# Layer norms at four stage changes of a decoder kernel, taken by halves of the tokens

## The chip, the cores and the metric

The kernel runs on one core of a Trainium2 chip. The metric is device time in microseconds, the median of several executions. Its engines are TensorE (PE, products; PEld its weight loads), VectorE (DVE), ScalarE (ACT), GpSimd (POOL) and SyncE (SP, which issues the DMAs). They run side by side, each takes its own instructions in order, and they meet at semaphores.

## The reference

Six sublayers, each with its layer norm ahead of it and its result added to x. There are 16 sequences of 56 tokens with 128 features.

```python
x = x + _L0_attn_ref(_layernorm(x), ...)
x = x + _L0_xattn_ref(_layernorm(x), ctx_1024, ...)          # 16 heads, 1500 keys
x = x + _L0_ffn_ref(_layernorm(x), ...)                      # 8 experts, best 2
x = x + _L1_attn_ref(_layernorm(x), ...)                     # rotary, causal
x = x + _L1_xattn_ref(ctx_1024, ctx_1024, _layernorm(x), ...)
x = x + _L1_ffn_ref(_layernorm(x), ...)
```

```python
def _layernorm(x, axis=-1, eps=1e-05):
    m = jnp.mean(x, axis=axis, keepdims=True)
    v = jnp.var(x, axis=axis, keepdims=True)
    return (x - m) / jnp.sqrt(v + eps)
```

## The kernel before

Two sequences, each padded to 64 slots, make a tile of 128 tokens; there are 8 tiles, and half 0 is tiles 0 to 3, half 1 tiles 4 to 7. `X` holds the stream with tokens on the partitions. Products need the features on the partitions, so a stage change is a chain over five engines:

- PE turns the last stage's result to token-major in PSUM (`transpose` of `YT`, or a projection), and DVE adds it to `X` (`add_to_x`, L920).
- DVE takes the statistics of a half (`bn_stats` L893, `bn_aggr` L897), adds eps (`variance`, L886); POOL takes the power -1/2 (`rsqrt`, L476); DVE normalises tile by tile (L911). `layer_norm` does add and statistics of half 0, then of half 1, then normalises half 0, then half 1.
- PE turns the normalised tiles (`transpose_tokens`, L1318) into two banks, ACT copies a bank a half to `HT` (`to_d_major`), and PE begins the next stage's products. While it waits, PE runs products that nobody reads (`keep_warm`, L1311).

The order is that in which each engine's block is written; nothing reorders it, and a wait holds all that stands behind it on that engine. The four stage changes that are touched, with the products that follow:

1. First self attention to large cross attention: 32 products with `G_sb` (L1533), alternating half 0 and half 1, copied to `qs0` by ACT (half 0, L710) and DVE (half 1, L1026). DVE also computes a low part of the first context there (`context_lo`), once ACT has made the high part.
2. Large cross attention to experts: `weigh_rest` ends the last sequence, `spread_sums` and `norm_out` scale it, 32 products with `WVO` (L1549) sum the heads of both halves, DVE adds bias and gate (L1085). After the norm stand the router's 16 narrow products (`router0`, L1564, two records each) and the first expert product (L1580). A product of fp32 operands makes two records in the trace.
3. Experts to second self attention: DVE adds the last expert (L1146), and after the norm PE makes 8 products with `wrot` (L1629) that DVE turns into keys and queries (L1159, L1163): keys of both halves, then queries. PE's first scores (L1334) wait for all queries.
4. Second self attention to second cross attention: products with `wqxT` (L1648), a DVE pass (`qp`, L1174), products with `wkx` (L1651), a DVE pass (`qx`, L1178), and the first scores (L1657), which wait for both halves.

In changes 1 and 4 DVE also scales the attention's last pair (`normalise(PAIRS - 1)`, L951) between the two halves, since the projection of half 1 needs it.

## Time and profile before

| | us |
|---|---|
| median of three runs | 1048.11 (1046.72 to 1049.96) |
| the profiled execution, its own time | 1046.24 |
| its span, first to last instruction | 1044.4 |
| PE busy | 981.7 (94%) |
| DVE, ACT, POOL busy | 748.3, 627.9, 342.8 |
| mean granted clock of PE | 0.986 |

The trace is one execution. Times in it count from the span's start; 1.8 us of the execution lie outside the span. The granted clock is a share of full speed: 1.00 is 2.4 GHz, 0.50 is 1.2 GHz. The start of an instruction in the timeline, and what ended the idle time before it, tell which wait came last.

### The profile page before, as it was taken

The numbers are of one execution on the slowest core, as the hardware profiler recorded it, in microseconds if no ns is written. First come the engines' busy times: TensorE is split into PE (matmuls) and PEld (weight loads), VectorE is DVE, ScalarE is ACT, GpSimd is POOL, SyncE is SP. The second block draws the span as 40 slices with busy tenths as digits, with TensorE's granted clock in tenths as the row PEclk, the third lists the DMA queues.
The fourth block names the chain that finished last, engine by engine and source line by source line (L and its number), as shares of the span: only waits on it lengthen the run. The fifth ranks groups of instructions, "written<-read, shape, count | busy, mean of one in ns | idle before, by whom it ended". The sixth has DMA issues, their size and how long they took to land.

```text
span 1044.4 us, 18968 instructions
## 1 busy us (share of the span) xinstructions
PE 981.7 (94%) x6498; PEld 815.8 (78%) x6498; DVE 748.3 (72%) x1724; ACT 627.9 (60%) x1408; POOL 342.8 (33%) x310
## 2 busy tenths in 40 slices
PE   6887899999999999999999999999999987889987
PEld 4564888988988988988988988988489974557746
DVE  4944877877878878878878878875076666844487
ACT  3534766766766766766766766764057763535464
POOL 7203224334234233233233243240046624610041
PEclk9999999999999999999999999999989998999999
DMA  5001011011011001001001001000183712059000
GB/s 145 3 31 40 20 39 51 29 36 53 29 33 55 29 32 57 29 31 58 29 29 59 29 29 59 29 1 1 41 238 115 202 49 72 3 192 280 2 1 19
DMA packets 25583, 59.49 MB, mean 57 GB/s; under 512 B 2980, under 2 KB 16292, under 8 KB 25540
## 3 DMA queue, kind: packets, MB, share of 16 engines
q1 hardware_dynamic: 25540, 58.91, 17.9%
q8 instruction: 28, 0.46, 0.2%
q14 instruction: 15, 0.12, 0.0%
HBM read 58.44 MB, written 0.46 MB: 56 GB/s over the span
## 4 chain that ended last, share of the span: by engine, by line
PE 76%; DVE 12%; issue 3%; ACT 3%; POOL 3%; SPq 1%; DMA 1%; DVEq 0%; POOLq 0%; ACTq 0%
PE psum L1450 13%; PE psum L1442 7%; PE psum L1458 7%; PE psum L1460 6%; PE psum L1459 6%; PE psum L1444 6%; PE psum L1443 6%; DVE work L1032 3%; PE psum L1533 2%; PE psum L1549 2%; PE psum L1657 2%; PE psum L1677 2%; DVE pTB_lo L1048 2%; PE psum L1580 1%; PE psum L1581 1%
## 5 line engine op out<-in xcount | busy, mean ns | idle before, releaser
L1032 DVE TENSOR_REDUCE work<-psum 128x1 f32<-128x500 f32 x336 | 224.7, 676 | 102.3 <-PE psum L1444 102.3
L731 ACT ACTIVATE work<-psum,work 128x500 f32<-128x500 f32 x336 | 223.2, 679 | 46.2 <-DVE work L1034 46.2
L1450 PEld LDWEIGHTS psum<-ident_sb,work 128*125 128x125 f32 x1344 | 193.0, 186 | 22.6
L1450 PE MATMUL psum<-ident_sb,work 128*125 128x128 f32 x1344 | 196.0, 272 | 0.0
L1442 PE MATMUL psum<-cT_hi,q_hi 128*128 128x500 f32 x336 | 152.3, 453 | 10.8 <-ACT work L731 8.5
L738 ACT ACTIVATE pTB_hi<-psum 125x512 fp32r<-125x512 f32 x192 | 111.4, 599 | 79.2 <-PE psum L1450 76.8
L1444 PE MATMUL psum<-cT_hi,q_lo 128*128 128x500 f32 x336 | 130.4, 388 | 0.0
L1443 PE MATMUL psum<-cT_lo,q_hi 128*128 128x500 f32 x336 | 130.0, 387 | 0.0
L738 ACT ACTIVATE pTA_hi<-psum 125x512 fp32r<-125x512 f32 x144 | 86.3, 599 | 70.8 <-PE psum L1450 69.4
L1048 DVE TENSOR_TENSOR pTB_lo<-psum,pTB_hi 125x512 fp32r<-125x512 f32 x192 | 119.8, 680 | 5.0 <-ACT pTB_hi L738 5.0
L517 POOL CAST cn_hi<-craw 125x768 fp32r<-125x768 f32 x32 | 26.4, 825 | 221.4 <-PE psum L1460 120.1
L1048 DVE TENSOR_TENSOR pTA_lo<-psum,pTA_hi 125x512 fp32r<-125x512 f32 x144 | 89.6, 678 | 0.0
L1442 PEld LDWEIGHTS psum<-cT_hi,q_hi 128*128 128x128 f32 x336 | 63.4, 189 | 24.7 <-ACT work L731 10.4
L1458 PE MATMUL psum<-pTB_hi,cn_hi 125*128 125x512 f32 x192 | 79.4, 413 | 1.7 <-DVE pTB_lo L1048 1.7
L1460 PE MATMUL psum<-pTB_hi,cn_lo 125*128 125x512 f32 x192 | 75.5, 393 | 0.0
L1459 PE MATMUL psum<-pTB_lo,cn_hi 125*128 125x512 f32 x192 | 74.9, 390 | 0.0
L527 POOL CAST q_hi<-qs 128x128 fp32r (+1 forms) x30 | 16.8, 559 | 172.4 <-PE psum L1444 172.4
L1444 PEld LDWEIGHTS psum<-cT_hi,q_lo 128*128 128x128 f32 x336 | 63.1, 188 | 13.0
L731 ACT ACTIVATION_READ_ACCUMULATOR work<-psum,work 128x1 f32 x336 | 69.5, 207 | 0.0
L1458 PE MATMUL psum<-pTA_hi,cn_hi 125*128 125x384 f32 x192 | 68.7, 358 | 0.0
L1443 PEld LDWEIGHTS psum<-cT_lo,q_hi 128*128 128x128 f32 x336 | 64.2, 191 | 2.5
L1460 PE MATMUL psum<-pTA_hi,cn_lo 125*128 125x384 f32 x192 | 64.8, 338 | 0.0
(262 smaller groups left out, 1879.3 us busy)
## 6 DMA issues: line engine op xcount, KB each, us to landing
craw<-ctx_in SPq DMA_DIRECT2D x16, 750.0 KB
ctraw<-ctxT_in SPq DMA_DIRECT2D x16, 750.0 KB, 4.1
ect<-ctxT_in SPq DMA_DIRECT2D x16, 750.0 KB, 6.1
ecr<-ctx_in SPq DMA_DIRECT2D x16, 672.0 KB
w1s<-w_in SPq DMA_DIRECT2D x8, 256.0 KB, 3.8
w2s<-w_in SPq DMA_DIRECT2D x8, 256.0 KB, 3.4
ecr<-ctx_in SPq DMA_DIRECT2D x16, 78.0 KB
fw_sb<-fw_in SPq DMA_DIRECT2D x2, 512.0 KB, 5.1
```

Of the source, the lines that this page charges most:

```text
L517: G.tensor_copy(cn_hi[:, j, :], craw0[:, j, :]).then_inc(cn_hi_ready, 1)
L731: A.activation(prow[t % 2][:, c * CW:(c + 1) * CW], bank[c][:, 0:CW], ACT.Exp, bias=nmax[:, t % 2:t % 2 + 1], accum_out=csum[:, t, c:c + 1 ...
L738: A.activation(pT_hi[g][:, CB * c:CB * (c + 1), w:w + P], bank[3 + c][0:KW, :].rearrange("p (j q) -> p j q", j=CB), ACT.Copy).then_inc(pT_ ...
L1032: V.reduce_max(cmax[:, t % 2, c:c + 1], bank[c][:, 0:CW], AX.X).then_inc(chunk_max, 1)
L1048: V.tensor_tensor(pT_lo[g][:, j, w:w + P], bank[3 + c][0:KW, :].rearrange("p (j q) -> p j q", j=CB), pT_hi[g][:, j, w:w + P].bitcast(F32), ...
L1442: T.matmul(o, q_hi[:, q], cT_hi[:, k], start=True, stop=False)
L1443: T.matmul(o, q_hi[:, q], cT_lo[:, k], start=False, stop=False)
L1444: T.matmul(o, q_lo[:, q], cT_hi[:, k], start=False, stop=True).then_inc(s_psum, 1)
L1450: ins = T.transpose(bank[3 + c][0:KW, j * P:(j + 1) * P], prow[t % 2][:, (CB * c + j) * KW:(CB * c + j + 1) * KW], ident[:])
L1458: T.matmul(o, cn_hi[:, j, :], pT_hi[g][:, j, :], start=(j == 0), stop=False)
L1459: T.matmul(o, cn_hi[:, j, :], pT_lo[g][:, j, :], start=False, stop=False)
L1460: ins = T.matmul(o, cn_lo[:, j, :], pT_hi[g][:, j, :], start=False, stop=(j == KB - 1))
```

## The change

A new `layer_norm_by_half` does everything for half 0 (add, statistics, a filler, normalise) and then everything for half 1, in place of `layer_norm` at the four changes. The next stage's instructions are split to suit:

- Change 1: PE turns half 0, makes four products of half 0 (`Q_LEAD`), turns half 1, then makes four of half 1, then alternates (`Q_ORDER`). ACT copies the four results between its two turns (`some_queries`). 11 warm products in place of 15.
- Change 2: PE sums the heads of half 0 before `weigh_rest`, its turn back stands after `spread_sums`, half 1's sum follows (with the turn of the normalised half 0 ahead of its last three products). POOL's power of half 0 moves ahead of the wait for both sums. 16 warm products in place of 20, in bank 4.
- Change 3: the add of the last expert is taken by halves too; the rotary products come as half 0's four, then half 1's four; 11 warm products are put in behind both turns back.
- Change 4: half 0 goes through both products before half 1 is turned; DVE's pass `qp` of half 0 is the filler of half 1's norm. 11 warm products in place of 15.

```diff
+            def layer_norm_by_half(dst, update, fill, kind=0):
+                for h in range(2):
+                    tiles = range(HALF_TILES * h, HALF_TILES * (h + 1))
+                    update(h)
...
+                    fill(h)
+                    norms[0] += 1
+                    dve.wait_ge(ln_rstd, norms[0])
+                    for t in tiles:
+                        V.tensor_scalar(dst[:, t, :], X[:, t, :], mv[:, t, 0:1], rstd[:, PAIRS * kind + t:PAIRS * kind + t + 1],
+                                        ALU.subtract, ALU.mult).then_inc(ln_out, 1)
...
-            layer_norm(X, (ZN,), (1,), msa_update, lambda: context_lo(0))
+            layer_norm_by_half(ZN, msa_update, lambda h: context_lo(0) if h else last_pair(), 1)
...
+            def experts_update(h):
                 dve.wait_ge(down_scaled, 2 * E0 - 1 + h)
                 dve.wait_ge(down_added, 2 * (E0 - 3) + h + 1)
                 V.tensor_tensor(halves(YT, h), halves(YT, h), ytmp[h], ALU.add).then_inc(down_added, 1)
+                add_experts(h)
...
+            def fill(h):
+                if h == 0:
+                    last_pair()
+                    clear_pads()
+                else:
+                    query(0)
+            layer_norm_by_half(Z, msa_update, fill)
+            folded_query(0)
+            query(1)
+            folded_query(1)
...
+            to_d_major(col_at["x_ln_g"], col_at["x_ln_b"], between=some_queries)
...
-            keep_warm(15)
-            transpose_tokens(ZN, 0, 3, zT_psum)
-            pe.wait_ge(zT_ready, 4)
+            keep_warm(11)
+            transpose_tokens(ZN, 0, 3, zT_psum, 0)
             pe.wait_ge(g_ready, 4)
-            for n in range(2 * HEADS):
+            for k, n in enumerate(Q_ORDER):
+                if k == 0:
+                    pe.wait_ge(zT_ready, 3)
+                if k == Q_LEAD:
+                    transpose_tokens(ZN, 0, 3, zT_psum, 1)
+                    pe.wait_ge(zT_ready, 4)
...
+            sum_heads(0, range(HEADS))
             for part in range(PARTS):
                 weigh_rest(BATCH, part)
             spread_sums(0, BATCH)
             spread_sums(1, BATCH)
+            turn_back(0, (2, 3), y_ready, 1)
             pe.wait_ge(oA_norm, BATCH)
             pe.wait_ge(oB_norm, BATCH)
+            sum_heads(1, range(HEADS - 3))
+            transpose_tokens(Z, 0, 4, zT_psum, 0)
+            sum_heads(1, range(HEADS - 3, HEADS))
+            turn_back(1, (2, 3), y_ready, 2)
+            keep_warm(16, 4)
+            transpose_tokens(Z, 0, 4, zT_psum, 1)
```

The order in which PE works at change 3 (L1620 turns the experts' sum back, L1318 turns normalised tokens, L1629 makes rotary products, L1334 the first scores). Before:

```order
L1620 MATMUL psum<-ident_sb,work 128x128 [waits down_added]
L1620 MATMUL psum<-ident_sb,work 128x128 x3
...
L1318 MATMUL psum<-ident_sb,work 128x128 [waits ln_out]
...
L1629 MATMUL psum<-work,wrot_sb 128x448 [waits late_loaded,zT_ready]
L1629 MATMUL psum<-work,wrot_sb 128x448 x7
L1636 MATMUL psum<-wv_sb,twiced 112x32 [waits q1_ready,twice_ready]
L1636 MATMUL psum<-wv_sb,twiced 112x32 x7
L1334 MATMUL psum<-kxd,qTd 64x448 [waits heads_spread1,q1_ready]
```

Now (the same work stands on L1611, L1377, L1692, L1699 and L1393):

```order
L1611 MATMUL psum<-ident_sb,work 128x128 [waits down_added]
L1611 MATMUL psum<-ident_sb,work 128x128 x3
L1370 MATMUL psum<-ident_sb 128x128 x11
L1377 MATMUL psum<-ident_sb,work 128x128 [waits ln_out]
L1377 MATMUL psum<-ident_sb,work 128x128 x3
L1692 MATMUL psum<-work,wrot_sb 128x448 [waits zT_ready]
L1692 MATMUL psum<-work,wrot_sb 128x448 x3
L1377 MATMUL psum<-ident_sb,work 128x128 [waits ln_out]
L1377 MATMUL psum<-ident_sb,work 128x128 x3
L1692 MATMUL psum<-work,wrot_sb 128x448 [waits zT_ready]
L1692 MATMUL psum<-work,wrot_sb 128x448 x3
```

The warm products and the second pair of turn and products are new places; the warm products stand behind half 1's turn back.

The order in which DVE works at change 3. Before:

```order
L1146 TENSOR_TENSOR work<-work,WVO 128x8x56 [waits down_added,down_scaled] x2
L920 TENSOR_TENSOR X<-X,psum 128x512 [waits back_psum]
...
L886 TENSOR_SCALAR vare<-mv 128x4 [waits dve_chain]
L920 TENSOR_TENSOR X<-X,psum 128x512 [waits back_psum]
...
L886 TENSOR_SCALAR vare<-mv 128x4 [waits dve_chain]
L911 TENSOR_SCALAR work<-X,mv,rstd 128x128 [waits ln_rstd]
```

Now (the add of the last expert is L1193, the add to the stream L959, the normalising L917):

```order
L1193 TENSOR_TENSOR work<-work,WVO 128x8x56 [waits down_added,down_scaled]
L959 TENSOR_TENSOR X<-X,psum 128x512 [waits back_psum]
...
L911 TENSOR_SCALAR vare<-mv 128x4 [waits dve_chain]
L1196 MEMSET qTd 128x16x8
L917 TENSOR_SCALAR work<-X,mv,rstd 128x128 [waits ln_rstd,dve_chain]
L917 TENSOR_SCALAR work<-X,mv,rstd 128x128 x3
L1193 TENSOR_TENSOR work<-work,WVO 128x8x56 [waits down_added,down_scaled]
L959 TENSOR_TENSOR X<-X,psum 128x512 [waits back_psum]
```

Half 1's expert add, on which PE's second turn back waits, now stands behind the normalising of half 0.

The order in which PE works at the end of the large cross attention, change 2. Before:

```order
L1460 MATMUL psum<-pTB_hi,cn_lo 128x512
L1472 MATMUL psum<-ident_sb,work 128x128 [waits row_recip,oA_raw]
...
L1472 MATMUL psum<-ident_sb,work 128x128 [waits late_sums,oB_raw]
...
L1549 MATMUL psum<-qs,WVO 128x448 [waits oB_norm,oA_norm]
L1549 MATMUL psum<-qs,WVO 128x448 x31
```

Now (spread sums L1531, head sums L1604, turn back L1611, turn of tokens L1377):

```order
L1604 MATMUL psum<-qs,WVO 128x448 x16
L1517 MATMUL psum<-pTB_hi,cn_hi 128x512 [waits pT_lo_ready]
...
L1531 MATMUL psum<-ident_sb,work 128x128 [waits late_sums,oB_raw]
...
L1611 MATMUL psum<-ident_sb,work 128x128 [waits y_ready]
...
L1604 MATMUL psum<-qs,WVO 128x448 [waits oB_norm,oA_norm]
L1604 MATMUL psum<-qs,WVO 128x448 x12
L1377 MATMUL psum<-ident_sb,work 128x128 [waits ln_out]
...
L1604 MATMUL psum<-qs,WVO 128x448 x3
```

Sixteen of the 32 sums stand ahead of the weighing and of its wait.

## Rows read from the trace of the kernel before

**Rows 1.** Busy time by stretch: us, PE, PEld, DVE, ACT, POOL, PEclk, DMA.

```profile
90.00:719.00 629.00, 618.91 (x3561) 546.56 (x3562) 502.63 (x1065) 433.50 (x1037) 209.50 (x203) 1.00 0.10 37
...
857.00:878.50 21.50, 14.12 (x51) 7.97 (x50) 15.84 (x45) 3.83 (x6) 7.03 (x5) 0.76 0.46 143
```

**Rows 2.** Timeline, fourth change: start, us, engine, line, operation, count, [idle before].

```profile
915.35 3.51 PE L1311 MATMUL psum<-ident_sb 128*128 128x128 f32 x30
...
917.93 2.15 DVE L911 TENSOR_SCALAR work<-X,mv,rstd 128x128 f32<-128x128 f32 x8
...
920.13 0.66 PE L1318 MATMUL psum<-ident_sb,work 128*128 128x128 f32 x4 [0.37 <-DVE work L911]
...
921.47 1.77 PE L1648 MATMUL psum<-work,wqxT_sb 128*128 128x448 f32 x4 [0.69 <-ACT work L638]
...
922.53 1.44 DVE L1174 TENSOR_SCALAR qp<-psum,cols_sb 128x448 f32<-128x448 f32 x2 [2.46 <-PE psum L1648]
...
925.76 1.48 PE L1657 MATMUL psum<-ect,qx 128*64 128x500 f32 x6 [0.72 <-DVE qx L1178]
```

**Rows 3.** Timeline, third change.

```profile
857.67 1.15 DVE L1146 TENSOR_TENSOR work<-work,WVO 128x448 f32<-128x448 f32 x2
...
861.39 1.02 POOL L476 TENSOR_TENSOR rstd<-vare,neghalf 128x4 f32<-128x4 f32 x1 [7.77 <-DVE vare L886]
...
867.49 8.87 PE L1629 MATMUL psum<-work,wrot_sb 128*128 128x448 f32 x16 [0.69 <-ACT work L638]
...
875.97 0.62 DVE L1163 TENSOR_TENSOR qTd<-shd,psum 128x448 f32<-128x448 f32 x1
...
877.82 0.62 DVE L1163 TENSOR_TENSOR qTd<-shd,psum 128x448 f32<-128x448 f32 x1
...
878.49 0.98 PE L1334 MATMUL psum<-kxd,qTd 64*64 64x448 f32 x8
```

**Rows 4.** Stretches of one microsecond, columns as in the first group: the granted clock.

```profile
57.00:58.00 1.00, 1.00 (x14) 1.00 (x12) 0.93 (x8) 1.00 (x2) 0.00 (x0) 0.50 0.77 318
...
60.00:61.00 1.00, 1.00 (x9) 1.00 (x9) 0.84 (x2) 1.00 (x3) 0.00 (x0) 0.82 0.00 0
...
766.00:767.00 1.00, 1.00 (x12) 1.00 (x10) 0.62 (x1) 0.83 (x2) 0.92 (x2) 0.96 0.73 257
...
862.00:863.00 1.00, 0.00 (x0) 0.00 (x0) 0.96 (x7) 0.00 (x0) 0.41 (x1) 0.74 1.15 432
...
872.00:873.00 1.00, 1.00 (x3) 0.53 (x2) 0.85 (x2) 0.00 (x0) 0.69 (x1) 0.64 0.00 0
```

**Rows 5.** Timeline, first change.

```profile
58.44 4.52 PE L1311 MATMUL psum<-ident_sb 128*128 128x128 f32 x30
...
63.43 1.45 ACT L643 ACTIVATE work<-psum,cols_sb 128x512 f32<-128x512 f32 x2 [2.29 <-PE psum L1318]
...
65.99 0.54 ACT L710 ACTIVATE qs<-psum 128x448 f32<-128x448 f32 x1 [1.11 <-PE psum L1533]
...
66.74 0.62 DVE L1026 COPY qs<-psum 128x448 f32<-128x448 f32 x1 [3.85 <-PE psum L1533]
```

**Rows 6.** Timeline, end of the large cross attention.

```profile
722.30 0.50 PE L1458 MATMUL psum<-pTB_hi,cn_hi 125*128 125x512 f32 x1 [1.73 <-DVE pTB_lo L1048]
...
730.64 0.49 PE L1472 MATMUL psum<-ident_sb,work 128*128 128x128 f32 x3
...
733.01 24.29 PE L1549 MATMUL psum<-qs,WVO 128*128 128x448 f32 x64 [0.87 <-DVE qs L1059]
```

**Rows 7.** Timeline, second change.

```profile
758.83 0.69 DVE L920 TENSOR_TENSOR X<-X,psum 128x512 f32<-128x512 f32 x1 [0.63 <-PE psum L1554]
...
761.12 1.01 POOL L476 TENSOR_TENSOR rstd<-vare,neghalf 128x4 f32<-128x4 f32 x1 [1.79 <-DVE vare L886]
...
765.48 0.66 PE L1318 MATMUL psum<-ident_sb,work 128*128 128x128 f32 x4 [0.59 <-DVE work L911]
...
768.49 0.72 PE L1580 MATMUL psum<-z_hi,w1h 128*128 128x448 f32 x1
```

More of the change, by code:

```diff
@@ L52, in build @@
     KV1 = 4
+    Q_LEAD = 4
+    Q_ORDER = [2 * h for h in range(Q_LEAD)] + [2 * h + 1 for h in range(Q_LEAD)] + list(range(2 * Q_LEAD, 2 * HEADS))
     WVO_BANKS = (6, 0, 7, 1)
@@ L55, in build @@
     F_BANKS = (2, 3, 4, 5)
+    ROT_BANKS = (2, 3, 6, 7, 4, 5, 0, 1)
     QP_BANKS, QX_BANKS = (5, 6), (7, 2)
@@ L1142, in _ @@
                     scale_expert((g - LAG) // FC)
-            for h in range(2):
+            add_experts = add_to_x((4, 5), back_psum, (5, 6))
+            def experts_update(h):
                 dve.wait_ge(down_scaled, 2 * E0 - 1 + h)
@@ L1162, in _, with query @@
                     dve.wait_ge(dve_chain, chain[0])
-                    V.tensor_tensor(dst[:, HALF * h:HALF * (h + 1), 0:SEQ], turned, half_bank((2 + m) % 8), ALU.subtract).then_inc(ready, 1)
-            msa_update = attention(1, True, (7, 8), lambda part: None, abias, afold)
+                    V.tensor_tensor(dst[:, HALF * h:HALF * (h + 1), 0:SEQ], turned, half_bank(ROT_BANKS[m]), ALU.subtract).then_inc(ready, 1)
+            msa_update, last_pair = attention(1, True, (7, 8), lambda part: None, abias, afold)
             def clear_pads():
                 link(V.memset(qx[:, :, SEQ:SLOT], 0.0))
-            layer_norm(X, (Z,), update=msa_update, between=clear_pads)
-            for h in range(2):
+            def query(h):
                 dve.wait_ge(qp_psum, h + 1)
@@ L1306, in _, with keep_warm, transpose_tokens @@
             norms = [0]
-            def keep_warm(products):
+            def keep_warm(products, b=0):
                 for _ in range(products):
-                    T.matmul(bank[0][:, 0:P], ident[:], ident[:], start=True, stop=True)
-            def transpose_tokens(src, to, count, done):
-                for t in range(PAIRS):
+                    T.matmul(bank[b][:, 0:P], ident[:], ident[:], start=True, stop=True)
+            def transpose_tokens(src, to, count, done, h=None):
+                for t in range(PAIRS) if h is None else range(HALF_TILES * h, HALF_TILES * (h + 1)):
                     if t % 4 == 0:
@@ L1539, in _, with sum_heads, turn_back @@
             cross(BATCH - 1, False, True)
+            def sum_heads(g, heads):
+                for h in heads:
+                    ins = T.matmul(half_bank(g), WVO[:, h, :], qs0[:, HALF * g:HALF * (g + 1), h, :], start=(h == 0), stop=(h == HEADS - 1))
+                    if h == HEADS - 1:
+                        ins.then_inc(y_psum, 1)
+            def turn_back(h, banks, ready, count):
+                pe.wait_ge(ready, count)
+                for t in range(HALF_TILES * h, HALF_TILES * (h + 1)):
+                    ins = T.transpose(bank[banks[h]][:, (t % 4) * P:(t % 4 + 1) * P], tile(YT, t), ident[:])
+                ins.then_inc(back_psum, 1)
+            sum_heads(0, range(HEADS))
             for part in range(PARTS):
```

112 lines of the change are left out of this document (60 added, 52 removed).

## The prediction

> **What bounds the kernel now.** I read the busy time by stretch first. Between 90 and 719 us, the large cross attention, PE works 618.91 of 629.00 us [rows 1]; nothing in it is edited, so that stretch only shifts. The stage changes are otherwise: PE works 14.12 of 21.50 us at the third, at a granted clock of 0.76 [rows 1], and each is one chain PE, DVE, POOL, DVE, PE, ACT, PE. So I read the timeline there, and for each change ask one thing: when does the instruction start on which the next stage hangs? That stage then shifts by the same amount. I take the changes from the plainest to the richest, and give each as a shift in us, minus for earlier.
>
> **Change 4.** What waits last is the first scores at 925.76 [rows 2]. The reader is to see three prices. Warm products cost 3.51 us for 30 records, 0.117 each. From a half's turn (920.13) to the first product (921.47) are 1.34 us. From that product to DVE's pass (922.53) are 1.06 us [rows 2]. Normalising 8 tiles takes 2.15 us, so a half takes 1.1 [rows 2].
>
> Now: 22 warm records from 915.35 end at 917.92, and half 0 (normalised by 916.3, as its power is ready before the last pair is done) is turned at once. Product 919.26, `qp` of half 0 920.32 to 921.03 (half of 1.44), PE's second product 921.06. But `qp` of half 0 is DVE's filler: DVE waits there for PE, and half 1's normalise is queued behind it though its power is ready some 1.4 us sooner. It runs 921.03 to 922.13. PE waits for it, turns half 1 at 922.17, then product 923.51, `qp` 924.57, second product 925.31, copy 926.37, 0.7 long, scores 927.1. Before, both halves went through each step together. The warm products saved (8 records, 0.9 us) and the earlier half 0 are given back, since half 1 now starts a whole round trip later: **+1.3 us**. Bounds: +1.0 if DVE takes up each step 0.1 sooner; +3.3 if the clock falls here (the slower rival). POOL's bias add, 2.35 us behind half 1's normalise, moves with it and has nothing behind it for 60 us.
>
> **Change 3.** What waits last is the first scores at 878.49, just behind the last query pass at 877.82 [rows 3]. Before, DVE added the last expert for both halves in 1.15 us [rows 3] while PE turned, and half 1's statistics ran while POOL took half 0's power. Now PE's second turn back waits for half 1's expert add, which stands on DVE behind the normalise of half 0. Queued behind that wait on PE are the 11 warm products, half 0's turn and half 0's rotary products, and so ACT's copies and DVE's rotary passes.
>
> Step by step: POOL's power of half 0 stands at 861.39 for 1.02 [rows 3], as before. Normalise 862.45 to 863.55; expert add, 0.57, to 864.13; turn back from 864.2. PE has then been idle since its first turn back ended near 859, so its clock is low (0.50 is 1.2 GHz, 1.00 is 2.4): before, it fell between 862 and 863 after such a gap and came back near 872.6, when PE had worked without a gap from 867.49 [rows 3, 4], 5.1 us. At low clock a turn back of four takes 0.9 (8 x 0.117), so the warm products start at 865.1, and a record takes 0.234. With work from 864.2 I take full clock at 869.3, the same 5.1 us later; by then 18 of 22 records are done, and the end is 869.8. Half 1 is normalised by then (add 865.4, 2.3 us to its power, 1.0, 1.1: 869.8). Half 0's products start 869.8 + 1.34 = 871.15. Four take 3.0, half 1 is turned at 874.15, its products start at 875.5. Three DVE passes make the keys or queries of a half, 1.85 us from one group to the next (875.97 to 877.82 [rows 3]). Half 1's keys start 1.06 behind their product, at 876.6, and their third pass at 878.0; the queries' third pass starts at 879.85 and ends at 880.5, against 878.44: **+2.0 us**. The rotary products themselves got faster, 3.0 for four against 8.87 for eight [rows 3], and that is in the sum. Bounds: the clock comes back as soon as at change 1 (fallen at 57, back within 60 to 61 [rows 4]): +1.1; it stays low through the warm products and half 0's products: +3.7. POOL's first key copies and ACT's doubled tokens end before PE wants them in either case.
>
> **Change 1.** Before, PE's 30 warm records took 4.52 us from 58.44, part of it at half clock (0.50 between 57 and 58, back between 60 and 61 [rows 4, 5]), and the 32 products began at 64.93, ACT's two copies (1.45 together) being the last link [rows 5]. Now 8 records less at full clock save 0.9, and only one copy stands ahead: warm products end 62.02, turn 0.64, copy 0.73, products from 63.44, 1.5 us sooner. Then it is given back. A product takes 0.75 (24.29 us for 32 in the like stage at 733 [rows 6]). Four of half 0 alone use two banks, so the third waits 0.15 for ACT's copy (ACT starts 1.06 after a product and takes 0.54 [rows 5]). ACT must copy all four ahead of its second turn, and PE waits on that turn: fourth product 65.86, its copy to 67.46, turn to 68.2, next product 68.25 where 66.44 would have been gapless. Half 1's first four wait once for DVE's copy (0.62 [rows 5]), 0.2. 1.8 + 0.2 against 1.5: **+0.5 us**. Bounds: had PE had full clock from the start, the warm products would end near 60.2 and ACT be free at 61.1, and the new kernel would start near 61.5 where the old waits for half 1 in any case: -0.9; above, +0.7.
>
> **Change 2.** Here a real wait is filled. PE stood 1.73 us ahead of 722.30 [rows 6]. Sixteen half-0 sums need no wait (bank 0 is free, sequences 0 to 7 were scaled long ago), so they run 720.57 to 732.57. Weighing takes 8.34 (722.30 to 730.64), the way to the second sums 2.37 (to 733.01) [rows 6]: 743.3. Thirteen sums, a turn of four tiles (0.45), three sums: end 755.75 against 757.0, **-1.25**. Moved along: the weight loads that SP issues behind the end of the weighing leave some 10 us later, at 741, and POOL wants them after 756. POOL's power of half 0 now stands ahead of the wait for the sums, but its statistics are ready near 746, so nothing is held.
>
> Half 0 is normalised under those sums. Only half 1 is left behind them: gate pass 0.74, turn back 0.7, add; from add to power 2.29 (758.83 to 761.12), power 1.01 [rows 7], normalise 1.1. Its turn is at 762.05 against 765.48 [rows 7]: another **-2.15**. From there to the first expert product were 3.01 us (768.49 [rows 7]), with the router at a clock that fell behind 766 [rows 4]. Now half 0's router part runs while ACT copies half 1: 2.1 at full clock, about 3.0 if it falls as before: -0.9 to 0, taken -0.5. Sum **-3.9 us**. Bounds: -3.3 and -4.8 (with full clock through the first expert products DVE's gate chain, now the limit, gains a little more). The experts behind it are bound by PE and shift whole.
>
> A rule of the Trainium skill, "TensorE: Matmul & The Clock Gate", Part 4 (PE-mode transpose), speaks against this change: a transpose doesn't count as busy for the clock as a product does, and from the end of the warm products on change 4 is transposes and short products. By the rule the clock falls there and the sum is about 1050.0, without it 1048.0. The row that bears on it is the fall behind 766, after two turns and the first narrow router products [rows 4]; it agrees, though gaps stand there too.
>
> **The rivals.**
>
> - *Forecast: what change 2 wins, 3, 4 and 1 give back.* +1.3 + 2.0 + 0.5 - 3.9 = -0.1 us on the profiled execution's 1046.24, 1046.1. That execution lies 1.87 under the median, so 1048.0 on the median's footing. In changes 3 and 4 the change doesn't do what its words say, as the waits above show.
> - *Faster: the clock is kind.* Full clock at change 1 (-0.9) and after 2 (-4.8), early return at 3 (+1.1), +1.3 at 4: -3.3, 1044.8. For it: where the clock falls isn't set by the program alone, and the three runs lie 3.2 us apart. Against: the gaps of 3 and 1 are there in both kernels.
> - *Faster still: the halves hide one another everywhere*, as the words say: 4 would gain its 0.9 us of warm products, 3 start its products near 865, about -2.5, 1 keep its 1.5: -8.8, 1039.3. Against it stands the order in which PE and DVE work at 3 and 4.
> - *Slower: low clock where PE now works in pieces.* Place: changes 3 and 4. In 4, from 919.26 to 927.1 PE has four products of 0.75 and one turn, with waits between; before, the clock held there. If it falls, the next scores and transposes run at half rate for as long as low stretches lasted before, from 57 to past 60 up to 862 to past 872 [rows 4], and with waits between them cost 1 to 3 us, taken 2.0; if change 3 also stays low through half 0's rotary products, 1.7 more: 1051.7. It decides from about 3.2 us of loss on. Against: at 4 the gaps are each under 0.8 us.
>
> **How the numbers follow.** Forecast 0.60, kind clock 0.20, full hiding 0.05, low clock 0.15. A measurement of this kernel tells 0.3% (3.1 us) from no change. The forecast's own spread, from the bounds, is some 2 us each way, which leaves it inside; the kind clock lies at the edge and I count it faster: faster 0.25, same 0.60, slower 0.15. The range, 1044.2 to 1051.2, takes in the bounds and the kind clock, and leaves out full hiding and the low clock.
>
> **What would show it.** Change 2 right: head sums begin where PE stood idle near 720.6, and the first expert product comes 3.3 to 4.8 us sooner. Change 3 right: PE idle between the two turns back, warm products at half clock behind them, first scores later by 1 to 4 us behind the second change's shift. Change 4 right: DVE's half 1 normalise right behind `qp` of half 0, first scores later by 1 to 1.6 us. Change 1 right: a PE wait of about 1.2 us ahead of half 1's first product. Wrong would be a turn of half 0 at change 3 ahead of half 1's expert add, a granted clock below 1.00 at 4, or a shift that the experts or the second attention swallow.

## The result, and the profile after

The changed kernel takes 1046.28 us (median of 20 runs, 1044.66 to 1049.35), the kernel before on the same chip 1049.72 us (20 runs, 1046.54 to 1053.04). The ratio is 0.9972, 95% interval 0.9961 to 0.9983: by that ratio 2.9 us faster (3.4 by the medians). That is 0.28%, just inside the 0.3% that I had called no change, with an interval that reaches past it, and some 3 us better than the sum I had made (-0.1). The profiled execution of the changed kernel has a span of 1045.3 us, 0.9 more than that of the kernel before: one execution of each can't show a gain of this size, and the sections below say why.

By stretch, as in [rows 1]:

```profile
90.00:719.00 629.00, 618.13 (x3549) 545.92 (x3550) 501.44 (x1062) 431.14 (x1032) 209.41 (x203) 1.00 0.10 37
857.00:878.50 21.50, 14.34 (x74) 10.47 (x78) 14.87 (x43) 3.29 (x5) 7.00 (x5) 0.84 0.44 142
```

In the cross attention PE is as full as before, and at the third change about as busy at a higher clock (the window is the same, the changed kernel's experts end 1.15 us sooner in it).

The four places, in the changed kernel's timeline (columns as in [rows 2]). **Third change**, to be laid beside [rows 3]:

```profile
857.28 0.63 PE L1611 MATMUL psum<-ident_sb,work 128*128 128x128 f32 x4 [1.34 <-DVE work L1193]
...
861.43 1.11 DVE L917 TENSOR_SCALAR work<-X,mv,rstd 128x128 f32<-128x128 f32 x4 [1.14 <-POOL rstd L477]
862.46 0.62 DVE L1193 TENSOR_TENSOR work<-work,WVO 128x448 f32<-128x448 f32 x1
863.13 1.11 PE L1611 MATMUL psum<-ident_sb,work 128*128 128x128 f32 x4 [5.22 <-DVE work L1193]
...
864.04 3.64 PE L1370 MATMUL psum<-ident_sb 128*128 128x128 f32 x22
...
868.80 0.30 PEld L1692 LDWEIGHTS psum<-work,wrot_sb 128*128 128x128 f32 x2 [0.92 <-ACT work L647]
...
878.26 0.21 PEld L1393 LDWEIGHTS psum<-kxd,qTd 64*64 64x64 f32 x8 [0.40 <-DVE qTd L1210]
```

PE's second turn back (863.13) sits behind 5.22 us of idle time that DVE's expert add (862.46) ends, and that add stands behind half 0's normalise (861.43). The 22 warm records take 3.64 us, about 2 us of it at half clock (PEclk 0.50 from 865 to 866 us, 0.91 from 866 to 867). **Fourth change**, beside [rows 2]:

```profile
919.96 0.68 DVE L1220 TENSOR_SCALAR qp<-psum,cols_sb 128x448 f32<-128x448 f32 x1 [1.77 <-PE psum L1711]
920.56 1.11 DVE L917 TENSOR_SCALAR work<-X,mv,rstd 128x128 f32<-128x128 f32 x4
...
921.72 0.42 PEld L1377 LDWEIGHTS psum<-ident_sb,work 128*128 128x128 f32 x4 [0.73 <-DVE work L917]
...
926.60 0.20 PEld L1719 LDWEIGHTS psum<-ect,qx 128*64 128x64 f32 x4 [1.44 <-DVE qx L1225]
```

Half 1 is normalised (920.56) only behind `qp` of half 0 (919.96), as the order says. **First change**, beside [rows 5]:

```profile
63.64 3.40 PE L1595 MATMUL psum<-work,G_sb 128*128 128x448 f32 x8 [0.96 <-ACT work L652]
...
67.51 0.78 ACT L652 ACTIVATE work<-psum,cols_sb 128x512 f32<-128x512 f32 x1
...
68.34 1.77 PE L1595 MATMUL psum<-work,G_sb 128*128 128x448 f32 x4 [0.87 <-ACT work L652]
```

The products start at 63.64 instead of 64.93, and PE then waits 0.87 us for ACT's second turn. **Second change**, beside [rows 6, 7]:

```profile
721.09 1.47 PE L1509 MATMUL psum<-ident_sb,work 128*125 128x128 f32 x12
722.40 12.19 PE L1604 MATMUL psum<-qs,WVO 128*128 128x448 f32 x32
```

```profile
765.99 0.45 PE L1647 MATMUL psum<-z_hi,w1h 128*128 128x448 f32 x1
...
766.34 1.29 POOL L571 TENSOR_TENSOR w1l<-w1s,w1h 128x512 fp32r<-128x512 f32 x1
...
766.69 1.02 DVE L1018 TENSOR_TENSOR g_eqc<-g_valc,g_m1c 128x64 f32<-128x64 f32 x1
...
770.59 0.74 PE L1647 MATMUL psum<-z_hi,w1h 128*128 128x448 f32 x1 [1.92 <-DVE h_lo L1155]
...
771.23 0.23 DVE L1018 TENSOR_TENSOR g_eqc<-g_val2c,g_m2c 128x64 f32<-128x64 f32 x1
```

The head sums follow PE's last turns (721.09) without a wait, and the first expert product stands at 765.99 instead of 768.49. But the 13th product (770.59) waits 1.92 us for DVE's split of the first hidden chunk, which stands inside DVE's gate chain. In the execution of [rows 7] PE did not wait there, since its first products ran at half clock. The wait is not new, though. A second execution of the kernel before, in which the clock held under the first twelve products, has it as well:

```profile
775.84 0.47 PE L1580 MATMUL psum<-z_hi,w1h 128*128 128x448 f32 x1 [1.87 <-DVE h_lo L1110]
```

**Steps.** For all executions that were profiled I cut the span at seven rows of PE's timeline: the first warm product of change 1, the end of the last of the 32 products behind it, the first expert product, the end of the last expert product, the first scores of the second attention, the first warm product of change 4, and the first scores of the second cross attention. In the kernel before these are 58.44, 89.25, 768.49, 857.09, 878.49, 915.35 and 925.76. "Missing" is the granted clock's shortfall between 90 and 760 us, the sum of 1 - PEclk over rows of one microsecond. The table leaves out the part ahead of change 1, 58.2 to 59.9 us.

| execution | change 1 | to experts (change 2) | missing | experts | change 3 | attention | change 4 | rest |
|---|---|---|---|---|---|---|---|---|
| before, as shown above | 30.81 | 679.24 | 0 | 88.60 | 21.40 | 36.86 | 10.41 | 118.64 |
| before, again | 30.56 | 681.96 | 3.4 | 89.89 | 20.97 | 35.29 | 10.41 | 120.39 |
| 1 alone | 30.37 | 682.06 | 5.1 | 88.83 | 20.75 | 35.31 | 10.40 | 120.36 |
| 2 alone | 32.56 | 676.59 | 1.7 | 88.80 | 20.74 | 35.28 | 10.41 | 120.33 |
| 3 alone | 31.16 | 680.93 | 3.4 | 88.94 | 22.53 | 35.29 | 10.40 | 118.73 |
| 4 alone | 30.35 | 680.23 | 1.7 | 88.88 | 20.67 | 38.02 | 11.43 | 118.68 |
| changed kernel | 31.34 | 676.11 | 1.7 | 89.95 | 22.32 | 36.90 | 11.44 | 118.70 |
| changed kernel, again | 30.37 | 676.40 | 1.7 | 88.92 | 22.51 | 35.30 | 11.44 | 120.33 |
| split sooner | 30.99 | 676.17 | 1.7 | 88.59 | 22.76 | 35.29 | 11.44 | 118.73 |
| both adds first | 30.65 | 677.12 | 3.4 | 88.75 | 18.41 | 36.73 | 11.44 | 118.73 |
| warm between | 30.42 | 677.57 | 3.4 | 88.59 | 20.12 | 38.01 | 11.44 | 118.75 |
| all four mended | 29.99 | 676.88 | 3.4 | 88.12 | 18.42 | 36.72 | 10.20 | 120.34 |
| mended, warmer | 30.04 | 676.67 | 3.4 | 89.12 | 18.42 | 36.72 | 10.21 | 120.25 |
| 2 and 3 mended | 30.36 | 678.34 | 5.1 | 88.37 | 19.16 | 35.30 | 10.41 | 118.67 |

Change 4 repeats to 0.01 us. The other columns move with the clock: the attention takes 35.3 us where it holds, 36.7 to 38.0 where it falls there, the rest 118.7 or 120.3. So the steps, like against like:

- Change 1: 30.65 undone (five executions, without the one where the clock fell among the products), 30.69 by halves (six): **0.0** on the mean. By where the clock fell it differs: 31.16 against 30.37 where it didn't fall there (3 alone; changed kernel, again), and 30.35 to 30.81 (three) against 30.99 and 31.34 where it was back only at 61 us.
- Change 2: at 1.7 missing 680.23 against 676.32 (mean of four), at 3.4 680.93 against 677.06 (of four, 3 alone being the one undone with both falls early in the stage; before, again had its second at 725 us), at 5.1 682.06 against 678.34: -3.9, -3.9 and -3.7. The part from PE's last turns ahead of the head sums (719.10 in the kernel before, 721.09 in the changed one) to the first expert product leaves out the cross attention, which isn't edited. Where the clock holds in it, it takes 48.60 to 48.63 undone (1, 3 and 4 alone) and 44.89 to 44.91 by halves (seven executions): **-3.7**.
- Change 3: 20.91 undone (five), 22.53 by halves (four): **+1.6**.
- Change 4: 10.41 against 11.44: **+1.0**.

Together -1.1 us. The measured 2.9 (2.1 in the second comparison, below) is more. The rest goes along with a higher clock: the listed runs of the kernel before have a mean granted clock of 0.981 to 0.984 in four comparisons, those of the changed kernel 0.988. A part of that lies inside change 3 and is counted there already (the shortfall is 5.1 us in the five undone and 3.4 in the four by halves). Where the remainder comes from is not shown.

### The profile page after: what moved, and what is told of

Same layout as the page of the kernel before. It is cut to its first block, busy times and chain, and to the rows that moved or that the text cites. A ratio compares the mean times of both kernels' runs of the same rounds, so it can differ in the third digit from the quotient of the medians.

```text
span 1045.3 us, 18965 instructions
## 1 busy us (share of the span) xinstructions
PE 979.3 (94%) x6496; PEld 814.9 (78%) x6496; DVE 749.4 (72%) x1724; ACT 627.1 (60%) x1408; POOL 342.7 (33%) x310
## 3 DMA queue, kind: packets, MB, share of 16 engines
HBM read 58.44 MB, written 0.46 MB: 56 GB/s over the span
## 4 chain that ended last, share of the span: by engine, by line
PE 77%; DVE 12%; issue 4%; ACT 3%; POOL 3%; SPq 1%; DMA 1%; DVEq 0%; POOLq 0%; ACTq 0%
PE psum L1509 13%; PE psum L1501 7%; PE psum L1517 6%; PE psum L1519 6%; PE psum L1518 6%; PE psum L1503 6%; PE psum L1502 6%; DVE work L1069 3%; PE psum L1595 2%; PE psum L1604 2%; PE psum L1719 2%; PE psum L1739 2%; DVE pTB_lo L1085 2%; PE psum L1647 1%; PE psum L1669 1%
## 5 line engine op out<-in xcount | busy, mean ns | idle before, releaser
L477 POOL TENSOR_TENSOR rstd<-vare,neghalf 128x4 f32<-128x4 f32 x18 | 18.4, 1029 | 177.8 <-DVE vare L911 89.7
```

## The experiments

### The kernel before against itself

No edit. It was run for the clock of each execution.

> The kernel before, unchanged, against itself: ratio 1.000, interval about +-0.001. What it is for: each execution of it is listed with its mean granted clock, which the runs of before beside the changed kernel were not. If the changed kernel's 2.9 us come from less work in the chain, before and after should lie on two lines, before some 3 us above at the same clock. If they come from the clock (after loses fewer stretches at 1.2 GHz), both lie on one line and before has the lower clocks.

Measured: 1049.79 against 1048.85 us, ratio 1.0012 (1.0000 to 1.0024). Same code differs by a microsecond, so no ratio here is read closer than that. Time follows the clock: among the 28 runs beside it, the four at 0.986 took 1046.8 to 1048.2 us, and the four at 0.981 or lower 1049.5 to 1051.8. It follows only roughly, since the two at 0.988 took 1048.4 and 1048.6. The changed kernel's runs at 0.992 took 1044.7 to 1045.4, those at 0.983 1047.8 to 1049.4. At 0.983 the means of the two kernels lie 0.7 us apart (1049.5 and 1048.8). Neither line of the expectation is the whole: part is work, and part goes with the clock.

### Each change alone

The kernel before with the hunks of one stage change. The second alone:

```diff
+            sum_heads(0, range(HEADS))
             for part in range(PARTS):
                 weigh_rest(BATCH, part)
...
+            sum_heads(1, range(HEADS - 3))
+            transpose_tokens(Z, 0, 4, zT_psum, 0)
+            sum_heads(1, range(HEADS - 3, HEADS))
```

> The kernel before with the second stage change alone by halves (end of the large cross attention to the experts). My theory: nearly the whole gain is here, -3.1 us (first expert product 4.5 us sooner, of which 1.35 are given back while DVE's gate chain holds the third chunk): ratio 0.9970, between 0.9960 and 0.9978. Rival, every stage change gains by its halves: about a quarter of the whole, -0.7 us, ratio 0.9993.

Measured: 1044.63 against 1048.85 us, ratio 0.9959 (0.9944 to 0.9974), -4.2 us, a little more than the range I gave, at a mean clock of 0.984, that of the kernel before. So this is work and not clock, and the rival (a quarter of the gain) falls. PE's products there:

```profile
767.74 0.45 PE L1647 MATMUL psum<-z_hi,w1h 128*128 128x448 f32 x1
...
768.88 0.57 PE L1648 MATMUL psum<-z_lo,w1h 128*128 128x448 f32 x1
...
771.50 0.47 PE L1649 MATMUL psum<-z_hi,w1l 128*128 128x448 f32 x1
772.34 0.47 PE L1647 MATMUL psum<-z_hi,w1h 128*128 128x448 f32 x1 [0.36 <-DVE h_lo L1160]
```

Here the clock fell under the first twelve products (0.57 each), they ended as DVE's split came, and the 13th waited only 0.36 us. In the changed kernel's profiled execution they ran at full clock (0.36 each), waited 1.92, and the clock fell behind the wait. Its experts took 89.95 and not 88.80; the kernel before, again, with the same order of events, has 89.89.

The third alone, and the fourth alone:

```diff
+            for h in range(2):
+                turn_back(h, (4, 5), down_added, 2 * (E0 - 2) + h + 1)
+            keep_warm(11)
+            for h in range(2):
+                transpose_tokens(Z, 0, 5, zT_psum, h)
```

> The kernel before with the third stage change alone (experts to the second attention). My theory: it costs 0.9 to 2.0 us, ratio 1.0009 to 1.0019, since half 1's expert add stands behind half 0's normalise on DVE; the forecast had +2.0, the two traces say +0.9. Rival, halves hide one another: -0.7 to -2.5 us, ratio 0.9993 to 0.9976.

```diff
+                else:
+                    query(0)
...
+            layer_norm_by_half(Z, msa_update, fill)
+            folded_query(0)
+            query(1)
+            folded_query(1)
```

> The kernel before with the fourth stage change alone (second attention to the second cross attention). My theory: +1.0 to +1.3 us, ratio 1.0010 to 1.0012, since half 1 goes a whole round trip later. Rival, halves hide one another: -0.9 us, ratio 0.9991. Rival, the clock falls at this place: +3.3 us, ratio 1.0031, and the granted clock between 915 and 930 us is under 1.00.

Measured: the third alone 1049.34, ratio 1.0009 (0.9995 to 1.0022); the fourth alone 1050.89, ratio 1.0029 (1.0010 to 1.0048), both against 1048.85. By the steps they cost +1.6 and +1.0. The fourth's ratio is higher than its step and than the range I gave, and near the 1.0031 of the rival with the low clock at this place. In the traces that rival is not borne out: the step is 11.43 or 11.44 in all six executions that have it, and in the fourth alone the clock there is

```profile
908.00:914.00 6.00, 5.31 (x66) 4.68 (x64) 1.25 (x2) 2.69 (x5) 0.20 (x1) 0.51 0.00 0
918.00:930.00 12.00, 8.35 (x43) 4.72 (x44) 6.66 (x22) 1.20 (x2) 3.36 (x2) 1.00 0.86 256
```

1.00 from 918 to 930 us, the step itself; what was low lies in the attention ahead of it, which the edit does not touch. But four of the eleven runs, at clocks of 0.976 to 0.980, took 1053.9 to 1056.5 us, and none of them has a trace. Where the clock fell in those isn't known, so for them the rival stays open.

The first alone:

```diff
+            keep_warm(11)
+            transpose_tokens(ZN, 0, 3, zT_psum, 0)
...
+                if k == Q_LEAD:
+                    transpose_tokens(ZN, 0, 3, zT_psum, 1)
+                    pe.wait_ge(zT_ready, 4)
```

> The kernel before with the first stage change alone (first attention to the large cross attention). By the traces so far its 32 products end 0.5 to 0.6 us later, measured from the warm products: my theory says ratio 1.0005, and PE waits 0.9 to 1.2 us ahead of half 1's first product. But the kernels with changes 2, 3 and 4 alone measured -4.2, +0.9 and +3.0 us, together -0.3, and all four together -2.9. The rival takes the rest for this one: -2.6 us, ratio 0.9975, and then through the clock, not the chain: a higher mean granted clock than before's 0.983, by one to two stretches at 1.2 GHz fewer.

Measured: 1049.42 against 1049.76 us, ratio 1.0001 (0.9984 to 1.0019). The rival (-2.6 us through this change) falls, and its higher clock too (0.982, as before). PE's wait is the same 0.87 as in the changed kernel:

```profile
63.34 3.39 PE L1594 MATMUL psum<-work,G_sb 128*128 128x448 f32 x8 [0.96 <-ACT work L651]
66.57 0.60 PE L1376 MATMUL psum<-ident_sb,work 128*128 128x128 f32 x4
68.04 4.26 PE L1594 MATMUL psum<-work,G_sb 128*128 128x448 f32 x10 [0.87 <-ACT work L651]
```

By their ratios the four alone add up to -0.2 us, with about 3 us of uncertainty on that sum. It contradicts neither the steps (-1.1) nor the whole.

### The changed kernel again

No edit.

> The changed kernel, unchanged, for a second trace and for the scatter of the measurement: ratio 0.997, interval within 0.996 to 0.9985. By steps the second trace should repeat: change 4 (warm products to first scores) 11.44 us against 10.41 before; change 3 (last expert product to first scores) 22.3 against 20.7 to 21.4; change 1 (warm products to the last of the 32 products) 31.3 against 30.4 to 30.8. What should not repeat is where the clock falls; each stretch at 1.2 GHz in PE's dense work costs 1.7 us.

Measured: 1046.31 against 1049.76 us, ratio 0.9980 (0.9965 to 0.9995). Change 3 at 22.51 and change 4 at 11.44 repeat; the clock fell in other places, and change 1 took 30.37, as it didn't fall among the warm products.

### The named waits taken away

Four edits on the changed kernel. Three are below: DVE's last expert adds (`add_last` is the wait and add of one half, taken out of `experts_update`), the order around `qp` at change 4 (on PE the second products stand behind both first ones too), and the split in the gate chain. The fourth is `Q_LEAD = 2` with ACT's copies behind both turns.

```diff
             def experts_update(h):
+                if h == 0:
+                    add_last(0)
+                    add_last(1)
                 add_experts(h)
...
-                else:
-                    query(0)
...
             layer_norm_by_half(Z, msa_update, fill)
+            query(0)
+            query(1)
             folded_query(0)
-            query(1)
...
                     link(V.reduce_max(t["k"][:], t["key"][:], AX.X))
+                    if m is t["m1"] and between:
+                        between()
```

> The changed kernel with the four named waits taken away: at 1 ACT turns half 1 ahead of its copies and only two products of half 0 lead; at 2 DVE splits the first hidden chunk two instructions of the gate chain earlier; at 3 DVE adds the last expert for both halves ahead of half 0's normalise; at 4 half 1 is normalised ahead of qp of half 0. If these waits are what the halves gave back, each step comes out shorter than in the changed kernel: 1 by 1.2 to 1.7 us, 2 by 1.0 to 1.5, 3 by 0.3 to 2.6, 4 by 1.7 to 2.2; together -6 us on the changed kernel, ratio to before 0.991. Rival, they were not what set the end (the clock or another engine is): under -2 us on the changed kernel, ratio 0.995 or more.

Measured: 1041.92 against 1049.76 us, ratio 0.9930 (0.9912 to 0.9948), by the ratios 7.3 us faster than before and 4 to 5 faster than the changed kernel. Against the changed kernel change 1 is 0.7 shorter (I had written 1.2 to 1.7), the experts 0.7 (1.0 to 1.5), change 3 4.1 (0.3 to 2.6), change 4 1.24 (1.7 to 2.2). So three waits were worth less than I thought and one more, and the attention gave 1.4 back. The rows that show two of the mends:

```profile
768.70 1.16 DVE L1155 TENSOR_TENSOR h_lo<-psum,h_hi 128x448 fp32r<-128x448 f32 x2
...
769.38 0.47 PE L1651 MATMUL psum<-z_hi,w1h 128*128 128x448 f32 x1 [0.56 <-DVE h_lo L1155]
```

```profile
913.52 1.11 DVE L917 TENSOR_SCALAR work<-X,mv,rstd 128x128 f32<-128x128 f32 x4 [1.12 <-POOL rstd L477]
914.55 0.68 DVE L1225 TENSOR_SCALAR qp<-psum,cols_sb 128x448 f32<-128x448 f32 x1
...
914.69 0.66 PE L1381 MATMUL psum<-ident_sb,work 128*128 128x128 f32 x4 [0.57 <-DVE work L917]
...
919.56 0.20 PEld L1724 LDWEIGHTS psum<-ect,qx 128*64 128x64 f32 x4 [1.44 <-DVE qx L1230]
```

DVE's split stands 1.2 us sooner and PE waits 0.56 instead of 1.92. At change 4 half 1 is normalised (913.52) ahead of `qp` (914.55), but then waits for its own statistics and POOL's power, so the step gains less than I wrote and is 0.2 under that of the kernel before.

The third change's edit alone:

> The changed kernel with one edit, at the third stage change: DVE adds the last expert for both halves ahead of half 0's normalise. My theory: PE's second turn back no longer waits for that normalise, the warm products follow at once and half 0 is turned some 3 to 5 us sooner; last expert product to first scores 19.7 to 22.0 us, against 22.3 in the changed kernel and 20.7 to 21.4 before. Rival, the clock sets this step: it stays at 1.2 GHz through half 0's rotary products and the step stays within 0.3 of 22.3.

Measured: 1045.65 against 1049.76 us, ratio 0.9959 (0.9940 to 0.9978); the step fell to 18.41 us, under the range I gave.

```profile
857.03 1.10 PE L1616 MATMUL psum<-ident_sb,work 128*128 128x128 f32 x8 [1.34 <-DVE work L1193]
857.97 2.62 PE L1375 MATMUL psum<-ident_sb 128*128 128x128 f32 x22
862.35 0.66 PE L1382 MATMUL psum<-ident_sb,work 128*128 128x128 f32 x4 [1.76 <-DVE work L917]
863.69 3.27 PE L1697 MATMUL psum<-work,wrot_sb 128*128 128x448 f32 x8 [0.69 <-ACT work L647]
...
874.10 0.98 PE L1398 MATMUL psum<-kxd,qTd 64*64 64x448 f32 x8 [1.23 <-DVE qTd L1215]
```

All eight turns back stand together, the warm products follow at full clock (2.62 for 22), and half 0 is turned at 862.35, where the changed kernel had 867.52. The clock held through the whole step. It fell later, inside the attention, which took 36.73 us instead of 35.3: 1.4 us of the gain.

### Is it the late add, or the queue behind it?

```diff
             for h in range(2):
                 turn_back(h, (4, 5), down_added, 2 * (E0 - 2) + h + 1)
-            keep_warm(11)
+                if h == 0:
+                    keep_warm(11)
```

> The changed kernel with one edit, at the third stage change: the 11 warm products stand between PE's two turns back instead of behind the second. DVE's order stays, so half 1's expert add and PE's second turn back come as late as before the edit. My theory, as the prediction had it, says that what costs is the queue behind that wait: without the 22 warm records there, half 0 is turned at once behind the turn back, first products some 3 us sooner than in the changed kernel, and the step from the last expert product to the first scores falls from 22.4 to about 19.3 us with the clock at 2.4 GHz, to about 21.7 if it still falls. Rival, the late expert add itself sets the end: the step stays at 22.4 within 0.3.

Measured: 1045.92 against 1048.42 us, ratio 0.9971 (0.9956 to 0.9985). The step is 20.12 us:

```profile
857.99 2.62 PE L1370 MATMUL psum<-ident_sb 128*128 128x128 f32 x22
863.37 0.66 PE L1611 MATMUL psum<-ident_sb,work 128*128 128x128 f32 x4 [2.77 <-DVE work L1193]
863.87 0.60 PE L1377 MATMUL psum<-ident_sb,work 128*128 128x128 f32 x4
865.15 4.97 PE L1693 MATMUL psum<-work,wrot_sb 128*128 128x448 f32 x8 [0.69 <-ACT work L647]
...
876.30 0.98 PE L1393 MATMUL psum<-kxd,qTd 64*64 64x448 f32 x8 [0.28 <-DVE qTd L1210]
```

The add is as late as it was (862.70) and the second turn back too (863.37), but half 0's turn follows at once, and the step loses 2.4 of 22.5 us. The edit also shortens PE's idle time, and the clock's shortfall in the step is 1.7 us instead of 3.4; the 2.4 holds both. So the price lies in what is queued behind the wait, as the prediction had it, and not in the late add itself: the rival falls. The clock fell for half 0's products (4.97 us for eight records against 3.27), between my two figures.

### The gate chain, two and three alone, and more warm products

The split alone (the last hunk above):

> The changed kernel with one edit, in the experts' first chunks: DVE splits the first hidden chunk two instructions of its gate chain earlier. My theory: the 1.92 us that PE waits for it ahead of the 13th expert product fall to about 0.6, and first to last expert product takes 88.1 us where the clock stays up through the first 13 products, against 88.75 to 88.95 in kernels without the edit. Rival, the gate chain isn't the limit there (POOL's split weights or ACT are): 88.75 to 88.95 as before.

Measured: 1047.05 against 1048.42 us, ratio 0.9989 (0.9973 to 1.0004). That can't be told from the changed kernel (0.9972 and 0.9980). PE's 13th product (770.05) has no wait left, but the clock was low under the twelve ahead of it, so the case where the edit should pay did not occur; experts 88.59. In the mended kernel, where the clock held, they took 88.12, and in the two other kernels with the edit, where it fell, 88.37 and 89.12. Settled is that the wait is DVE's, and not how much of a median it is worth.

```profile
769.68 0.57 PE L1649 MATMUL psum<-z_hi,w1l 128*128 128x448 f32 x1
770.05 0.46 PE L1647 MATMUL psum<-z_hi,w1h 128*128 128x448 f32 x1
```

Second and third change alone, both mended:

> The kernel before with the second and third stage changes alone by halves, both mended (DVE splits the first hidden chunk sooner; both expert adds ahead of half 0's normalise), 1 and 4 as before. By the steps: second change -3.9, experts -0.7, third change -2.5 with up to 1.4 given back where the clock falls in the second attention instead; -5.7 to -7.1 us, ratio 0.9932 to 0.9946. Rival, 1 and 4 by halves carry part of the mended kernel's -7.9 us: ratio 0.9955 or more.

Measured: 1044.04 against 1048.42 us, ratio 0.9956 (0.9936 to 0.9975), 4.4 us faster by the medians, less than the 5.7 to 7.1 that I had written and at the rival's edge; the runs spread from 1039.37 (clock 0.991) to 1046.73 (0.984). First and fourth change, mended, may carry some of the mended kernel's gain (0.7 and 0.2 by the steps), but its interval and that of the mended kernel overlap, so this is open.

The mended kernel with `keep_warm(18)` instead of `keep_warm(11)` at change 3:

> The mended kernel with 18 instead of 11 warm products at the third stage change, so that PE has no gap between the turns back and half 0's turn (1.76 us there in the mended kernel). In the mended kernel's trace the clock holds through the third change and falls behind it, from 874 to 882 us, in the second attention, which takes 36.7 us from its first scores to the next warm products against 35.3 where the clock holds. If that fall comes from PE's idle time at the third change, it goes away: 35.3 us, and the whole gains 0.5 to 1.4 us on the mended kernel, ratio to before 0.992. Rival, the attention's own waits make it fall: 36.7 stays, ratio 0.993.

Measured: 1040.53 against 1049.47 us, ratio 0.9912 (0.9887 to 0.9937), the lowest here, though not apart from the mended kernel's 0.9930.

```profile
857.88 4.18 PE L1374 MATMUL psum<-ident_sb 128*128 128x128 f32 x36
862.26 0.66 PE L1381 MATMUL psum<-ident_sb,work 128*128 128x128 f32 x4 [0.20 <-DVE work L917]
```

PE's gap ahead of half 0's turn went from 1.76 to 0.20 us, and in this execution nothing behind it moved: the attention still took 36.72 us with the clock falling in it (875 to 883 us). So closing the gap was not enough to keep the clock up here. But the execution that has the trace (1043.05 us, clock 0.986) is the slowest of the six, and four others ran at 0.989 to 0.991 and took 1039.6 to 1040.6. Whether the clock fell there in those isn't known, and whether the gap counts stays open.

## Why the prediction was right, and where it was wrong

**Change 2 (-3.9) was right: measured -3.7.** The head sums fill the wait, half 0's chain hides under half 1's sums, only half 1's chain is left behind. From the first head sum to the first expert product the forecast had 44.0 us, the trace has 43.6. That product came only 2.5 us sooner, under the 3.3 to 4.8 that I had named as the sign, because the sums began at 722.40 and not at 720.57; the paragraph on the unedited stretch, below, says why. The forecast named DVE's gate chain as the limit at full clock, and PE waits 1.92 us for it there. The kernel before does so too (1.87), so it is no price of the change. The experts shift whole: they take 88.6 to 88.9 with the change and without it, and 89.9 in one execution of each where the clock fell just behind that wait.

**Change 3 (+2.0): mechanism right, one term too large; measured +1.6 on the means, +0.9 on the two executions shown.** The order of events is the one forecast: expert add behind half 0's normalise, turn back behind it, warm products at half clock. Moved by the 1.15 us by which this execution's experts ended sooner, the forecast has the warm products at 863.95 (measured 864.04) and half 0's products at 870.0 (measured 868.80). The term that failed is the clock's return: I took 5.1 us from the turn back, 869.3, or 868.2 on this footing, with 18 of the 22 warm records at half clock. The warm products were at full clock from about 866.1 on, 3.0 us behind the turn back at 863.13, with some 9 records at half clock (an estimate from 3.64 us for the 22, where 22 at full clock take 2.62). The lower bound (+1.1), from the return at change 1, allowed for it.

**Change 4 (+1.3): right in mechanism, 0.3 too large.** Measured +1.03, the lower bound, which rested on each step being taken up 0.1 sooner. The low-clock rival did not come in any trace (second row below; the first bears on the unedited stretch, further down):

```profile
98.00:102.00 4.00, 4.00 (x16) 3.30 (x14) 1.66 (x3) 1.20 (x3) 3.01 (x3) 0.57 0.31 126
912.00:928.00 16.00, 10.67 (x66) 6.10 (x60) 9.85 (x36) 1.19 (x2) 4.37 (x3) 1.00 0.64 193
```

The granted clock is 1.00 from 912 to 928 us, with PE busy 10.67 of 16 us on warm products, turns and short products. The Trainium skill, "TensorE: Matmul & The Clock Gate", Part 4 (PE-mode transpose), says that a transpose doesn't count as busy for the clock as a product does; I had worked out from it a fall at this place. No traced execution shows one in this step, and 11.43 to 11.44 us in six of them says the same.

**Change 1 (+0.5): measured 0.0.** In the changed kernel's profiled execution the steps came close to the forecast (first product of half 1 forecast 68.25, measured 68.34; end forecast 0.5 later, measured 0.6), though PE's wait ahead of half 1 was 0.87 and not 1.2. But I took that execution's clock for all. Where the clock doesn't fall among the warm products, they end sooner and the end moves up by a microsecond (30.37); the lower bound, -0.9, had that case (-0.8 there, above).

**The term put at nothing lies in a stretch that nobody edited.** That "nothing in it is edited, so that stretch only shifts" failed for the two executions shown. Between 98 and 102 us, in the cross attention's first pass, the changed kernel has a clock of 0.57 (above); the kernel before had, in the one execution I was shown,

```profile
98.00:102.00 4.00, 2.65 (x16) 2.20 (x16) 3.23 (x8) 2.96 (x8) 2.38 (x2) 1.00 0.21 71
```

1.00, and its last turns ahead of the head sums stand at

```profile
719.10 1.47 PE L1450 MATMUL psum<-ident_sb,work 128*125 128x128 f32 x12
```

From the end of the 32 products to these turns it took 629.85 us, and the changed kernel 631.20 (89.89 to 721.09). In the twelve other executions the clock fell between 91 and 104 us each time, and the stretch took 631.2 to 633.5, changed or not. So the profiled execution of the kernel before was a lucky one. With 1.35 us lost here and as much in the experts, the changed kernel's trace came out 0.9 us longer although the four steps together are shorter. The distance to the median (1.87 us, which I carried over as a constant, and 3.5 from the median of 20 runs) was in part a clock that happened to hold.

The forecast was "no change", and so it is by the 0.3% set beforehand; but that is partly luck, as the range 1044.2 to 1051.2 was kept wide and the measured gain lies at the edge of the 0.3%. The sum of -0.1 was 1.0 off by its steps (1: 0.5, 3: 0.4, 4: 0.3 too high, 2: 0.2 too low), and the whole is another 1.0 to 1.8 us better than the steps. What that is stays open; the unedited stretch doesn't explain it, since it is no shorter in the changed kernels. One thing in the table points to a place: in all five executions with an untouched third change the clock fell between 900 and 938 us, costing 1.6 us or more in the attention or the rest; of the nine with that change by halves, four had no fall there (3 alone, split sooner, both adds first, 2 and 3 mended). Attention and rest together take 155.8 us in the mean of the five and 154.8 in the four with that change as it stands (3 alone, the changed kernel twice, split sooner), a difference of the right size. So few executions don't show a cause.

## What to carry to other kernels

Working by halves pays where a long independent piece of work covers half 0's whole chain (here 32 head sums over a norm, -3.7 us), and costs where the engines' in-order queues put half 1's first step behind half 0's last (a filler that waits for another engine, an add placed per half, warm products behind a wait). Read the order on each engine, not the idea, and move half 1's head start ahead of half 0's tail: with both expert adds first, change 3 fell from 22.5 to 18.4 us, and all four edits together turned 2.9 us into 7.3. Cut the spans of several executions at the same rows before believing a difference under half a per cent; one execution each would have said +0.9 us. And before calling a wait new, look for it in other executions of the kernel before: the 1.92 us for DVE's gate chain looked like the change's doing, and were there all along (1.87), hidden in the one execution shown by a low clock.

## What the runs showed of the hardware

A DVE operation can wait for one of POOL. In the changed kernel DVE's comparison of 128x64 took 1.02 us at 766.69, and ended 0.08 after POOL's 766.34 plus 1.29; the same operation on the same chain takes 0.23 with POOL idle (771.23). The other comparison took 1.07 at 768.55 beside POOL, and 0.22 in the mended kernel, where it starts (769.77) just after POOL's operation ends. Not every operation waits: a reduction beside the same POOL operation took 0.22 (766.43). The Trainium skill, "SBUF — State Buffer", "Who interferes with whom", says that DVE and GpSimd share one pair of ports under an exclusive lock; the trace agrees, with 0.8 us for each of two such meetings. Together that is most of PE's wait of 1.92 us behind the gate chain. In the kernel before, again, both meetings are there (1.02 and 1.06) with a wait of 1.87; the execution of [rows 7] had one (770.27, 1.07). No run took POOL's work away to test this.

The clock's falls sit at other places in each execution of the same program, and this is worth more than the change: 6.5 us between the fastest and slowest of 20 runs of the kernel before, with mean clocks from 0.976 to 0.988 over all that were listed. A fall costs 1.4 to 1.7 us in the second attention (35.3 to 36.7) and in the rest behind change 4 (118.7 to 120.3). In the unedited stretch of the cross attention one fall costs 1.4 to 1.9 (629.85 us without one, 631.20 to 631.71 with one, six executions). It costs little where PE would wait for another engine in any case: with the clock low under the first twelve expert products the experts took 88.8 to 88.9 us (1, 2, 3 and 4 alone; the changed kernel, again), against 89.9 where it held under them and fell behind the wait.
